# Expert stage of a ViT block: runs of four first and four second layers on TensorE, three PSUM bank pairs and two single banks, four weighings and then four additions on VectorE

## The chip, the core and the metric

The kernel runs on one core of one Trainium2 chip. The metric is device time in microseconds, the median of several executions. One more execution was taken with the hardware profiler, and every row below is from it.

## What is computed

128 images of 14 x 14 patches are turned into 197 tokens of 64 numbers each (196 patches and a class token), go through one attention layer, and then through a mixture of eight experts, of which each token uses its best two. The expert part of the reference, which this change is about, is:

```
logits = jnp.einsum('bsd,de->bse', xn, Wr) + br
top_vals, top_idx = jax.lax.top_k(logits, K)
w = jax.nn.softmax(top_vals, axis=-1)
w_full = jnp.einsum('bsk,bske->bse', w, jax.nn.one_hot(top_idx, E, dtype=w.dtype))
for e in range(E):
    h = jax.nn.gelu(jnp.einsum('bsd,dh->bsh', xn, W1[e]) + b1[e], approximate=False)
    y_e = jnp.einsum('bsh,hd->bsd', h, W2[e]) + b2[e]
    y = y + y_e * w_full[..., e, None]
```

The kernel computes all eight experts for every token and multiplies by `w_full`, which is zero for the six experts that a token does not use.

## The kernel before

Four images make a "quad": 32 quads, each a tile of 128 partitions (two images of 64 features, one above the other) by T = 394 columns (two images of 197 tokens, side by side). Stage one runs over the quads and does patch embedding, attention and routing. It leaves `h1_store` and `xn2_store` in SBUF and the routing weights in DRAM (`w_rows`). Stage two, the expert stage, runs over the quads again. The change is in stage two. The only thing that it does to stage one is to give some of its tiles (`sq1_hi` and its three fellows, `xn`, `z`) places in SBUF that stage two uses again.

The programs of the engines are written out by hand, one after the other, with semaphores between them; no planner moves anything. For expert e of quad u in stage two:

- TensorE, `first_layer` (L488): two matmuls, one per half of the partitions (64 rows each), into a pair of PSUM banks, `z1_banks[e % 2]`. There are two pairs.
- ScalarE, `gelus` (L615): one instruction that reads both banks of the pair and writes `gelu[e % 4]`.
- TensorE, `second_layer` (L496): two matmuls of 128 rows and 64 output partitions each, into one bank, `y_bank[e % 4]`. There are four such banks.
- VectorE, `weigh_expert` (L864): adds the bias, multiplies by the routing weight, writes `weighted[e % 2]`.
- VectorE, `add_expert` (L880): adds that to `result`, one expert after the other, each addition waiting for the one before.

TensorE's order (`quad`) is two first layers, two second layers, two first layers, and so on, the first layers being two experts ahead. A first layer waits for the GELU that frees its bank pair, a second layer for the GELU of its input (`gelu_ready`) and for the weighing that frees its bank (`weighted_ready`). VectorE alternates: weigh expert e, add expert e - 1. SyncE loads the routing weights of quad u + 2 (`wb`) when quad u is weighed, and stores `result` when it is summed. GpSimd copies the input `x2` of quad u + 2 when the first layers of quad u are done.

Of the kernel before, what the change touches and what calls it, by code (L numbers as in the profile page):

```python
# [5 lines left out]
def vit_block_program(nc, x, tok_w, columns, wq, wk, w1, b1, wr, br, w2, b2, mats, priority, w_rows, out):  # L6
# [7 lines left out]
    ALU = mybir.AluOpType  # L14
# [25 lines left out]
    with ctx:  # L40
# [65 lines left out]
        sq1_hi, sq1_lo, sq2_hi, sq2_lo = (sb(name, [P, T], f32r) for name in ("sq1_hi", "sq1_lo", "sq2_hi", "sq2_lo"))  # L106
        xn = [sb(f"xn{p}", [P, T]) for p in range(2)]
        z = [sb(f"z{p}", [P, T]) for p in range(2)]
# [96 lines left out]
        with ExitStack() as early:  # L205
            def sb_early(name, shape):
                return early.enter_context(nc.sbuf_tensor(name, shape, f32))
# [4 lines left out]
            probsT = [sb_early(f"probsT{b}", [C, 2, N]) for b in range(2)]  # L212

# [3 lines left out]
        gelu = [sb(f"gelu{b}", [P, 2, T]) for b in range(4)]  # L217
        weighted = [sb(f"weighted{b}", [P, T]) for b in range(2)]
        result = [sb(f"result{p}", [P, T]) for p in range(2)]

        z1_banks = [psum[:, 0:2, :], psum[:, 2:4, :]]
        y_bank = banks[4:8]
# [21 lines left out]
        with nc.Block() as block:  # L244
# [68 lines left out]
            def _(pe):  # L313
# [168 lines left out]
                def first_layer(u, p, e):  # L482
                    if e == 0:
                        pe.wait_ge(x2_ready, u + 1)
                    wait(pe, gelu_ready, E * u + e - 1)
                    for half in range(2):
                        a, b = D * half, D * half + D
                        last = nc.tensor.matmul(z1_banks[e % 2][:, half, 0:T], w1_gamma[a:b, e, :], x2[p][a:b, :],  # L488
                                                start=True, stop=True)
                    last.then_inc(z1_done, 1)  # L490

                def second_layer(u, p, e):
                    pe.wait_ge(gelu_ready, E * u + e + 1)
                    wait(pe, weighted_ready, E * u + e - 3)
                    for half in range(2):
                        last = nc.tensor.matmul(y_bank[e % 4][D * half:D * half + D, 0:T], w2_sb[:, e, :],  # L496
                                                gelu[e % 4][:, half, :], start=True, stop=True)
                    last.then_inc(y_done, 1)

                def quad(u, p, has_next, _):  # L500
                    for e in range(0, E, 2):
                        for d in range(2):
                            if e + 2 < E:
                                first_layer(u, p, e + 2 + d)
                            elif has_next:
                                first_layer(u + 1, 1 - p, d)
                        for d in range(2):
# [9 lines left out]
                first_layer(0, 0, 0)  # L517
                first_layer(0, 0, 1)
# [3 lines left out]
            def _(act):  # L522
# [89 lines left out]
                def gelus(u, p, e):  # L612
                    act.wait_ge(z1_done, E * u + e + 1)
                    wait(act, y_done, E * u + e - 3)
                    nc.scalar.activation(gelu[e % 4][:, :, :], z1_banks[e % 2][:, :, 0:T], ACT.Gelu,  # L615
                                         bias=b1_full[:, e:e + 1]).then_inc(gelu_ready, 1)

                def quad(u, p, has_next, _):
                    for e in range(E):
                        if e + 2 < E:  # L620
                            gelus(u, p, e + 2)
# [388 lines left out]
```

## Time and profile before

| | us |
|---|---|
| median of 3 runs | 861.68 (857.94 to 862.9) |
| the profiled execution, whole | 862.83 |
| its span, first to last instruction | 861.03 |
| TensorE (matmul) busy | 827.8, 96% |
| VectorE busy | 630.1, 73% |
| ScalarE busy | 506.0, 59% |
| GpSimd busy | 136.8, 16% |

The span is a part of the execution's own time: 1.80 us lie around it. Stage one takes the first 461.9 us; the expert stage takes the rest. Busy shares say how full an engine is over the whole span, not what waits for it: the parts of the profile that show an order in time (the chain that ended last, the timeline) say that.

### The profile page before, as it was taken

What the parts mean: (1) busy time and instruction counts of PE and PEld (TensorE: products, weight loads), DVE (VectorE), ACT (ScalarE), POOL (GpSimd) and SP (SyncE); (2) the same over time, 40 slices, a digit from 0 to 9 for tenths busy, and PEclk for the clock granted to TensorE, in tenths of its full rate; (3) what the DMA queues carried; (4) which work ended last, traced back from release to release, by engine and by line L of the source; (5) the groups of instructions that cost most, each with busy time, mean ns of one, the idle gap of its engine ahead of it and who ended that gap; (6) DMA issues with size and microseconds to landing.
All of it is one profiled execution on the core that took longest, in us unless ns stands there. A gap on an engine that the chain in (4) does not pass through costs nothing.

```text
span 861.0 us, 16890 instructions
## 1 busy us (share of the span) xinstructions
PE 827.8 (96%) x5014; PEld 403.9 (47%) x5014; DVE 630.1 (73%) x1427; ACT 506.0 (59%) x1162; POOL 136.8 (16%) x188
## 2 busy tenths in 40 slices
PE   5999999999999999999985999999999999999997
PEld 2455555555555555555553333333333333333332
DVE  1477788878878787787864677777777777777776
ACT  1376666666766766666643555555555555555554
POOL 0122222323223232232312000000000000000000
PEclk9899999999999999999955999999999999999999
DMA  9455455364453554544070366777667876777662
GB/s 359 168 211 205 147 211 189 149 230 163 179 222 139 203 207 145 212 178 162 5 152 5 75 146 146 147 169 153 146 142 148 169 150 144 146 150 169 147 145 65
DMA packets 54144, 137.78 MB, mean 160 GB/s; under 512 B 12256, under 2 KB 49504, under 8 KB 50144
## 3 DMA queue, kind: packets, MB, share of 16 engines
q1 hardware_dynamic: 54112, 137.38, 56.8%
q8 instruction: 17, 0.28, 0.1%
q14 instruction: 15, 0.12, 0.0%
HBM read 130.10 MB, written 7.26 MB: 160 GB/s over the span
## 4 chain that ended last, share of the span: by engine, by line
PE 94%; DVE 3%; ACT 1%; issue 1%; DMA 1%; DVEq 0%; SPq 0%; ACTq 0%
PE psum L488 23%; PE psum L496 22%; PE psum L334 16%; PE psum L384 7%; PE psum L372 6%; PE psum L398 6%; PE psum L442 3%; PE psum L467 3%; PE psum L457 2%; PE psum L419 2%; PE psum L409 1%; PE psum L431 1%; PE psum L420 1%; PE psum L432 1%; DMA xt<-x_in 1%
## 5 line engine op out<-in xcount | busy, mean ns | idle before, releaser
L615 ACT ACTIVATE gelu<-psum,b_full 128x788 f32<-128x788 f32 x256 | 220.9, 913 | 163.5 <-PE psum L488 163.5
L864 DVE SCALAR_TENSOR_TENSOR weighted<-psum,b_sb,wb 128x394 f32<-128x394 f32 x256 | 160.7, 628 | 100.4 <-PE psum L496 87.0
L488 PE MATMUL psum<-x,w_gamma 64*128 64x394 f32 x1024 | 207.0, 523 | 5.3 <-ACT gelu L615 5.0
L496 PE MATMUL psum<-gelu,w_sb 128*64 128x394 f32 x1024 | 198.8, 510 | 0.0
L334 PE MATMUL psum<-xt,tok_w_sb 128*64 128x392 f32 x768 | 156.4, 518 | 6.7 <-DMA xt<-x_in 6.7
L488 PEld LDWEIGHTS psum<-x,w_gamma 64*128 64x128 f32 x1024 | 89.2, 188 | 120.5 <-ACT gelu L615 81.5
L880 DVE TENSOR_TENSOR result<-weighted,result 128x394 f32<-128x394 f32 x224 | 125.4, 560 | 0.1
L496 PEld LDWEIGHTS psum<-gelu,w_sb 128*64 128x64 f32 x1024 | 62.4, 136 | 120.7 <-issue 88.1
L541 ACT ACTIVATE probs<-psum,nmax 99x197 f32<-99x197 f32 x256 | 108.3, 430 | 3.2 <-DVE nmax L748 3.2
L748 DVE TENSOR_REDUCE nmax<-psum 99x2 f32<-99x394 f32 x128 | 69.4, 563 | 50.0 <-PE psum L372 50.0
L917 POOL TENSOR_TENSOR probs<-probs,rsums 99x394 f32<-99x394 f32 x64 | 55.7, 871 | 207.7 <-DVE rsums L753 207.7
L384 PEld LDWEIGHTS psum<-mats_sb,probs 99*99 99x99 f32 x512 | 54.2, 173 | 46.9 <-issue 38.4
L334 PEld LDWEIGHTS psum<-xt,tok_w_sb 128*64 128x64 f32 x768 | 48.6, 139 | 56.4 <-issue 51.6
L939 POOL COPY x<-xn_store 128x394 f32 (+1 forms) x32 | 16.4, 515 | 342.8 <-PE psum L488 342.8
L384 PE MATMUL psum<-mats_sb,probs 99*99 99x99 f32 x512 | 70.5, 273 | 0.0
L550 ACT COPY probsT<-psum 99x394 f32<-99x394 f32 x64 | 31.2, 487 | 59.9 <-PE psum L384 59.9
L398 PE MATMUL psum<-probsT,xnT 98*64 98x197 f32 (+1 forms) x512 | 59.7, 356 | 1.0 <-issue 0.7
L372 PE MATMUL psum<-xn,z 64*99 64x197 f32 x512 | 60.6, 357 | 0.0
L765 DVE COPY probsT<-psum 99x394 f32<-99x394 f32 x64 | 36.1, 564 | 25.1 <-PE psum L384 25.1
L609 ACT ACTIVATE stat<-xc 128x394 f32<-128x394 f32 x32 | 17.1, 534 | 62.5 <-DVE xc L853 62.5
L541 ACT ACTIVATION_READ_ACCUMULATOR probs<-psum,nmax 99x1 f32 x256 | 53.4, 209 | 0.0
L372 PEld LDWEIGHTS psum<-xn,z 64*99 64x99 f32 x512 | 38.7, 167 | 18.7 <-issue 18.5
(92 smaller groups left out, 809.2 us busy)
## 6 DMA issues: line engine op xcount, KB each, us to landing
xt<-x_in SPq DMA_DIRECT2D x31, 2352.0 KB, 8.8
wb<-w_rows SPq DMA_DIRECT2D x64, 788.0 KB, 9.6
tokens_out<-result SPq DMA_DIRECT2D x32, 197.0 KB, 8.6
xt<-x_in SPq DMA_DIRECT2D x3, 784.0 KB, 6.4
w_rows<-w_turned SPq DMA_DIRECT2D x48, 16.0 KB, 6.3
h_store<-w_in SPq DMA_DIRECT2D x1, 512.0 KB, 6.1
w_sb<-w_in SPq DMA_DIRECT2D x1, 256.0 KB, 10.7
tok_w_sb<-tok_w_in SPq DMA_DIRECT2D x1, 192.0 KB, 2.3
```

The source lines that it names most:

```text
L334: last = nc.tensor.matmul(tok_bank[D * half:D * half + D, 0:2 * PATCHES], tok_w_sb[:, c, :], xt_now[:, c, half, :], start=(c == 0), stop=( ...
L372: last = nc.tensor.matmul(s_bank[half][0:C, c * N:c * N + N], z[p][a:b, s:s + C], xn[p][a:b, k * N:k * N + N], start=True, stop=True)
L384: last = nc.tensor.transpose(pT_bank[half][0:C, o0:o0 + C], probs[half][:, ic, START[jc]:START[jc] + C], identity[0:C, 0:C])
L398: last = nc.tensor.matmul(pv_bank[D * half:D * half + D, k * N:k * N + N], xnT[p][0:ROWS[jc], k, jc, D * half:D * half + D], probsT[half][ ...
L488: last = nc.tensor.matmul(z1_banks[e % 2][:, half, 0:T], w1_gamma[a:b, e, :], x2[p][a:b, :], start=True, stop=True)
L496: last = nc.tensor.matmul(y_bank[e % 4][D * half:D * half + D, 0:T], w2_sb[:, e, :], gelu[e % 4][:, half, :], start=True, stop=True)
L541: last = nc.scalar.activation(probs[half][:, c, :], s_bank[half][0:C, c * N:c * N + N], ACT.Exp, bias=nmax[:, q, c:c + 1], accum_out=psums ...
L615: nc.scalar.activation(gelu[e % 4][:, :, :], z1_banks[e % 2][:, :, 0:T], ACT.Gelu, bias=b1_full[:, e:e + 1]).then_inc(gelu_ready, 1)
L748: nc.vector.tensor_reduce(nmax[:, q, :], s_bank[half][0:C, 0:T].rearrange("p (c n) -> p c n", c=2), axis=AX.X, op=ALU.max, negate=True).th ...
L864: nc.vector.scalar_tensor_tensor(weighted[e % 2][:, :], y_bank[e % 4][:, 0:T], b2_sb[:, e:e + 1], wb[p][:, e, :], ALU.add, ALU.mult)\
L880: nc.vector.tensor_tensor(result[p][:, :], weighted[e % 2][:, :], base, ALU.add).then_inc(sum_ready, 1)
L917: nc.gpsimd.tensor_tensor(probs[half][:, :, :], probs[half][:, :, :], rsums[:, q, :].unsqueeze(2).to_broadcast([C, 2, N]), ALU.mult)\
```

## The change

TensorE now does four first layers in a row and then four second layers (`GROUP` is 4). First layers run four experts ahead. To allow this, the eight PSUM banks are divided anew: three pairs for the first layers (`z1_banks[e % 3]`) and two single banks for the second layers (`y_bank[e % 2]`), where there were two pairs and four banks. There are eight `gelu` tiles (one per expert) for four, and four `weighted` tiles for two. VectorE weighs four experts in a row and then adds four. The waits follow: a second layer now waits for the weighing two experts before it, where it waited for the one four before. SBUF for the larger tiles comes from laying some tiles of stage one in the memory that stage two reuses; those lines are left out of the diff.

```diff
--- before.py
+++ after.py
         wb = [sb(f"wb{p}", [P, E, T]) for p in range(2)]
-        gelu = [sb(f"gelu{b}", [P, 2, T]) for b in range(4)]
-        weighted = [sb(f"weighted{b}", [P, T]) for b in range(2)]
+        gelu = [sb(f"gelu{e}", [P, 2, T]) for e in range(E)]
+        weighted = [sb(f"weighted{b}", [P, T]) for b in range(4)]
         result = [sb(f"result{p}", [P, T]) for p in range(2)]
 
-        z1_banks = [psum[:, 0:2, :], psum[:, 2:4, :]]
-        y_bank = banks[4:8]
+        GROUP = E // 2
+        z1_banks = [psum[:, 0:2, :], psum[:, 2:4, :], psum[:, 4:6, :]]
+        y_bank = banks[6:8]
 
         x2_ready = sem("x2_ready")
         z1_done = sem("z1_done")
@@ -482,29 +484,29 @@
                 def first_layer(u, p, e):
                     if e == 0:
                         pe.wait_ge(x2_ready, u + 1)
-                    wait(pe, gelu_ready, E * u + e - 1)
+                    wait(pe, gelu_ready, E * u + (e - 2 if e > 2 else min(e, 1) - 1))
                     for half in range(2):
                         a, b = D * half, D * half + D
-                        last = nc.tensor.matmul(z1_banks[e % 2][:, half, 0:T], w1_gamma[a:b, e, :], x2[p][a:b, :],
+                        last = nc.tensor.matmul(z1_banks[e % 3][:, half, 0:T], w1_gamma[a:b, e, :], x2[p][a:b, :],
                                                 start=True, stop=True)
                     last.then_inc(z1_done, 1)
 
                 def second_layer(u, p, e):
                     pe.wait_ge(gelu_ready, E * u + e + 1)
-                    wait(pe, weighted_ready, E * u + e - 3)
+                    wait(pe, weighted_ready, E * u + e - 1)
                     for half in range(2):
-                        last = nc.tensor.matmul(y_bank[e % 4][D * half:D * half + D, 0:T], w2_sb[:, e, :],
-                                                gelu[e % 4][:, half, :], start=True, stop=True)
+                        last = nc.tensor.matmul(y_bank[e % 2][D * half:D * half + D, 0:T], w2_sb[:, e, :],
+                                                gelu[e][:, half, :], start=True, stop=True)
                     last.then_inc(y_done, 1)
 
                 def quad(u, p, has_next, _):
-                    for e in range(0, E, 2):
-                        for d in range(2):
-                            if e + 2 < E:
-                                first_layer(u, p, e + 2 + d)
+                    for e in range(0, E, GROUP):
+                        for d in range(GROUP):
+                            if e + GROUP < E:
+                                first_layer(u, p, e + GROUP + d)
                             elif has_next:
                                 first_layer(u + 1, 1 - p, d)
-                        for d in range(2):
+                        for d in range(GROUP):
                             second_layer(u, p, e + d)
 
 
@@ -514,8 +516,8 @@
                 pe.wait_ge(h1_ready, NQ)
                 pe.wait_ge(xc2_ready, NQ)
                 pe.wait_ge(expert_weights_loaded, 16 * 3)
-                first_layer(0, 0, 0)
-                first_layer(0, 0, 1)
+                for e in range(GROUP):
+                    first_layer(0, 0, e)
                 quads(pe, quad)
 
             @block.scalar
@@ -611,21 +613,21 @@
 
                 def gelus(u, p, e):
                     act.wait_ge(z1_done, E * u + e + 1)
-                    wait(act, y_done, E * u + e - 3)
-                    nc.scalar.activation(gelu[e % 4][:, :, :], z1_banks[e % 2][:, :, 0:T], ACT.Gelu,
+                    wait(act, y_done, E * u + e - 7)
+                    nc.scalar.activation(gelu[e][:, :, :], z1_banks[e % 3][:, :, 0:T], ACT.Gelu,
                                          bias=b1_full[:, e:e + 1]).then_inc(gelu_ready, 1)
 
                 def quad(u, p, has_next, _):
                     for e in range(E):
-                        if e + 2 < E:
-                            gelus(u, p, e + 2)
+                        if e + GROUP < E:
+                            gelus(u, p, e + GROUP)
                         elif has_next:
-                            gelus(u + 1, 1 - p, e + 2 - E)
+                            gelus(u + 1, 1 - p, e + GROUP - E)
 
                 steps(act, step)
                 act.preload_act_table_set("gelu_and_others")
-                gelus(0, 0, 0)
-                gelus(0, 0, 1)
+                for e in range(GROUP):
+                    gelus(0, 0, e)
                 quads(act, quad)
 
             @block.vector
@@ -860,15 +862,15 @@
                         else:
                             dve.wait_ge(wb_loaded[p], 16 * (u - p) + 32)
                     dve.wait_ge(y_done, E * u + e + 1)
-                    wait(dve, sum_ready, E * u + e - 1)
-                    nc.vector.scalar_tensor_tensor(weighted[e % 2][:, :], y_bank[e % 4][:, 0:T], b2_sb[:, e:e + 1],
+                    wait(dve, sum_ready, E * u + e - 3)
+                    nc.vector.scalar_tensor_tensor(weighted[e % 4][:, :], y_bank[e % 2][:, 0:T], b2_sb[:, e:e + 1],
                                                    wb[p][:, e, :], ALU.add, ALU.mult)\
                         .then_inc(weighted_ready, 1)
 
                 def add_expert(u, p, e):
-                    dve.wait_ge(weighted_ready, 8 * u + e + 1)
+                    dve.wait_ge(weighted_ready, E * u + e + 1)
                     if e > 0:
-                        dve.wait_ge(sum_ready, 8 * u + e)
+                        dve.wait_ge(sum_ready, E * u + e)
                         base = result[p][:, :]
                     else:
                         if isinstance(u, int):
@@ -877,21 +879,19 @@
                             dve.wait_ge(out_stored[p], 8 * (u - p))
                         dve.wait_ge(h1_ready, u + 1)
                         base = h1_store[:, u, :]
-                    nc.vector.tensor_tensor(result[p][:, :], weighted[e % 2][:, :], base, ALU.add).then_inc(sum_ready, 1)
-
-                def quad(u, p, has_next, _):
-                    for e in range(E):
-                        weigh_expert(u, p, e)
-                        if e > 0:
-                            add_expert(u, p, e - 1)
-                        elif not (isinstance(u, int) and u == 0):
-                            add_expert(u - 1, 1 - p, E - 1)
+                    nc.vector.tensor_tensor(result[p][:, :], weighted[e % 4][:, :], base, ALU.add).then_inc(sum_ready, 1)
+
+                def quad(u, p, *_):
+                    for e in range(0, E, GROUP):
+                        for d in range(GROUP):
+                            weigh_expert(u, p, e + d)
+                        for d in range(GROUP):
+                            add_expert(u, p, e + d)
 
                 steps(dve, step, {-1: set_up_attention})
                 for batch in range(BATCHES - 2, BATCHES):
                     turn_weights(batch)
                 quads(dve, quad)
-                add_expert(NQ - 1, 1, E - 1)
 
             @block.gpsimd
             def _(pool):
```

On TensorE, the end of the program (last quad), before. Names: `x_1` is the quad's input, `gelu` and `psum` the tiles above; x4 is two layers of two matmuls.

```order
L496 MATMUL psum<-gelu,w_sb 64x394 x4
L488 MATMUL psum<-x_1,w_gamma 128x394 x4
L496 MATMUL psum<-gelu,w_sb 64x394 x4
L488 MATMUL psum<-x_1,w_gamma 128x394 x4
L496 MATMUL psum<-gelu,w_sb 64x394 x8
```

The same place on TensorE now:

```order
L498 MATMUL psum<-gelu,w_sb 64x394 x8
L490 MATMUL psum<-x_1,w_gamma 128x394 x8
L498 MATMUL psum<-gelu,w_sb 64x394 x16
```

The runs are twice as long, and the last run of second layers has eight experts for four.

On VectorE, the end of the program before:

```order
L864 SCALAR_TENSOR_TENSOR weighted0<-psum,b2_sb,wb1 128x394 [waits sum_ready,y_done]
L880 TENSOR_TENSOR result1<-weighted1,result1 128x394 [waits sum_ready,weighted_ready]
L864 SCALAR_TENSOR_TENSOR weighted1<-psum,b2_sb,wb1 128x394 [waits sum_ready,y_done]
L880 TENSOR_TENSOR result1<-weighted0,result1 128x394 [waits sum_ready,weighted_ready]
L880 TENSOR_TENSOR result1<-weighted1,result1 128x394 [waits sum_ready,weighted_ready]
```

The same place on VectorE now:

```order
L866 SCALAR_TENSOR_TENSOR weighted0<-psum,b2_sb,wb1 128x394 [waits sum_ready,y_done]
L866 SCALAR_TENSOR_TENSOR weighted1<-psum,b2_sb,wb1 128x394 [waits sum_ready,y_done]
L866 SCALAR_TENSOR_TENSOR weighted2<-psum,b2_sb,wb1 128x394 [waits sum_ready,y_done]
L866 SCALAR_TENSOR_TENSOR weighted3<-psum,b2_sb,wb1 128x394 [waits sum_ready,y_done]
L882 TENSOR_TENSOR result1<-weighted0,result1 128x394 [waits sum_ready,weighted_ready]
L882 TENSOR_TENSOR result1<-weighted1,result1 128x394 [waits sum_ready,weighted_ready]
L882 TENSOR_TENSOR result1<-weighted2,result1 128x394 [waits sum_ready,weighted_ready]
L882 TENSOR_TENSOR result1<-weighted3,result1 128x394 [waits sum_ready,weighted_ready]
```

The four weighings stand together ahead of the four additions, where each weighing had an addition behind it.

## Rows read from the trace of the kernel before

**Rows 1.** Windows view, expert stage: length, busy us (instructions) by engine, clock, DMA, GB/s.
```profile
500.00:840.00 340.00, 340.00 (x1816) 133.05 (x1816) 250.71 (x456) 195.26 (x227) 14.43 (x28) 1.00 0.72 152
```

**Rows 2.** Chain that ended last, in the expert stage: start us, us, what.
```profile
600.37 1.47 PE psum L496 x8
601.84 1.52 PE psum L488 x8
603.37 1.47 PE psum L496 x8
```

**Rows 3.** Timeline, TensorE: start, length, what, count [idle before <- what ended it].
```profile
600.30 0.20 PEld L496 LDWEIGHTS psum<-gelu,w_sb 128*64 128x64 f32 x4 [0.56 <-issue]
...
600.68 0.14 PEld L496 LDWEIGHTS psum<-gelu,w_sb 128*64 128x64 f32 x2 [0.19 <-ACT gelu L615]
601.01 0.14 PEld L496 LDWEIGHTS psum<-gelu,w_sb 128*64 128x64 f32 x2 [0.19 <-issue]
...
601.77 0.96 PEld L488 LDWEIGHTS psum<-x,w_gamma 64*128 64x128 f32 x8 [0.61 <-ACT gelu L615]
601.77 1.59 PE L488 MATMUL psum<-x,w_gamma 64*128 64x394 f32 x8
...
603.30 0.20 PEld L496 LDWEIGHTS psum<-gelu,w_sb 128*64 128x64 f32 x4 [0.56 <-issue]
603.30 1.54 PE L496 MATMUL psum<-gelu,w_sb 128*64 128x394 f32 x8
...
604.77 0.60 PE L488 MATMUL psum<-x,w_gamma 64*128 64x394 f32 x2
```

**Rows 4.** Timeline in narrow windows, single passes: last of second layers, then of first layers.
```profile
601.34 0.50 PE L496 MATMUL psum<-gelu,w_sb 128*64 128x394 f32 x2
602.21 0.19 PEld L488 LDWEIGHTS psum<-x,w_gamma 64*128 64x128 f32 x2
602.54 0.19 PEld L488 LDWEIGHTS psum<-x,w_gamma 64*128 64x128 f32 x2
602.87 0.50 PE L488 MATMUL psum<-x,w_gamma 64*128 64x394 f32 x2
```

**Rows 5.** Timeline, TensorE, the last run of second layers.
```profile
852.16 2.87 PE L496 MATMUL psum<-gelu,w_sb 128*64 128x394 f32 x16
```

**Rows 6.** Timeline, VectorE and ScalarE, same stretch as rows 3.
```profile
601.23 0.63 DVE L864 SCALAR_TENSOR_TENSOR weighted<-psum,b_sb,wb 128x394 f32<-128x394 f32 x1 [0.69 <-PE psum L496]
...
601.77 0.56 DVE L880 TENSOR_TENSOR result<-weighted,result 128x394 f32<-128x394 f32 x1
602.44 0.63 DVE L864 SCALAR_TENSOR_TENSOR weighted<-psum,b_sb,wb 128x394 f32<-128x394 f32 x1
602.83 1.72 ACT L615 ACTIVATE gelu<-psum,b_full 128x788 f32<-128x788 f32 x2 [1.35 <-PE psum L488]
```

**Rows 7.** Chain, start of stage two: a GELU releases a first layer's weight load.
```profile
469.02 0.93 ACT gelu L615
469.94 0.04 issue
469.99 1.02 PE psum L488
```

**Rows 8.** Chain in stage one: VectorE releases TensorE through a sequencer's wait.
```profile
41.80 0.58 DVE probsT L765
42.38 0.14 issue
42.52 0.69 PE psum L398 x5
```

**Rows 9.** Timeline, end of the program: the last weighing, the last two additions.
```profile
856.71 0.63 DVE L864 SCALAR_TENSOR_TENSOR weighted<-psum,b_sb,wb 128x394 f32<-128x394 f32 x1
857.26 1.23 DVE L880 TENSOR_TENSOR result<-weighted,result 128x394 f32<-128x394 f32 x2
```

**Rows 10.** Timeline, the start of stage two, TensorE.
```profile
469.99 3.00 PE L488 MATMUL psum<-x,w_gamma 64*128 64x394 f32 x8 [5.00 <-ACT gelu L615]
...
472.92 2.89 PE L496 MATMUL psum<-gelu,w_sb 128*64 128x394 f32 x8
475.74 1.70 PE L488 MATMUL psum<-x,w_gamma 64*128 64x394 f32 x8
```

**Rows 11.** Windows view as rows 1, between the stages and just after.
```profile
440.00:475.00 35.00, 22.93 (x98) 13.42 (x94) 17.28 (x47) 13.79 (x33) 7.60 (x12) 0.50 0.26 47
475.00:480.00 5.00, 5.00 (x28) 1.97 (x24) 3.56 (x7) 1.90 (x3) 0.00 (x0) 0.90 0.17 20
```

More of the change, by code:

```diff
@@ L104, in vit_block_program @@
         stat2 = sb("stat2", [P, T])
-        sq1_hi, sq1_lo, sq2_hi, sq2_lo = (sb(name, [P, T], f32r) for name in ("sq1_hi", "sq1_lo", "sq2_hi", "sq2_lo"))
-        xn = [sb(f"xn{p}", [P, T]) for p in range(2)]
-        z = [sb(f"z{p}", [P, T]) for p in range(2)]
         nmax = sb("nmax", [C, 4, 2])
@@ L205, in vit_block_program, with sb_early @@
         with ExitStack() as early:
-            def sb_early(name, shape):
-                return early.enter_context(nc.sbuf_tensor(name, shape, f32))
+            def sb_early(name, shape, dt=f32):
+                return early.enter_context(nc.sbuf_tensor(name, shape, dt))
             xt = [sb_early(f"xt{p}", [P, KC, 2, 2 * PATCHES]) for p in range(2)]
@@ L212, in vit_block_program @@
             probsT = [sb_early(f"probsT{b}", [C, 2, N]) for b in range(2)]
+            sq1_hi, sq1_lo, sq2_hi, sq2_lo = (
+                sb_early(name, [P, T], f32r) for name in ("sq1_hi", "sq1_lo", "sq2_hi", "sq2_lo"))
+            xn = [sb_early(f"xn{p}", [P, T]) for p in range(2)]
+            z = [sb_early(f"z{p}", [P, T]) for p in range(2)]
         x2 = [sb(f"x2_{p}", [P, T]) for p in range(2)]
         wb = [sb(f"wb{p}", [P, E, T]) for p in range(2)]
-        gelu = [sb(f"gelu{b}", [P, 2, T]) for b in range(4)]
-        weighted = [sb(f"weighted{b}", [P, T]) for b in range(2)]
+        gelu = [sb(f"gelu{e}", [P, 2, T]) for e in range(E)]
+        weighted = [sb(f"weighted{b}", [P, T]) for b in range(4)]
         result = [sb(f"result{p}", [P, T]) for p in range(2)]
-        z1_banks = [psum[:, 0:2, :], psum[:, 2:4, :]]
-        y_bank = banks[4:8]
+        GROUP = E // 2
+        z1_banks = [psum[:, 0:2, :], psum[:, 2:4, :], psum[:, 4:6, :]]
+        y_bank = banks[6:8]
         x2_ready = sem("x2_ready")
```

## The prediction

> **What bounds the kernel now.** I read the page's busy times first, then the windows view of the expert stage, then the chain that ended last, and last the timeline of a few microseconds of that stage. In the windows view TensorE is busy for all of the 340 us between 500 and 840, at the full clock (2.4 GHz), with VectorE at 251 us and ScalarE at 195 us [rows 1]. The chain agrees: it runs along TensorE alone, first layers (L488) and second layers (L496) in turn, 1.52 and 1.47 us for two experts, and nothing between them [rows 2]. So the stage costs TensorE's own time, 3.00 us for two experts (from 601.77 to 604.77), 12.0 us a quad [rows 3]. The question is what these 3.00 us hold, and whether TensorE stays the only bound.
>
> The starts of single passes tell. Inside a run of one kind, the next pass comes after 0.33 us: 600.68, 601.01, 601.34 for second layers, 602.21, 602.54, 602.87 for first layers [rows 3, 4]. Around a change of kind it takes longer: 601.34 to 601.77 is 0.43, and the pass after it comes 0.44 later (602.21); 602.87 to 603.30 is 0.43, and then 0.38 (to 603.68). Eight passes at 0.331 would be 2.65 us, so two changes of kind (one each way) cost 3.00 - 2.65 = 0.35 us. That a run without a change doesn't pay it is seen in the last 16 records, two runs' worth of second layers in one: 2.87 us, which is 0.38 + 6 x 0.33 + 0.50 for the last pass [rows 5]. The Trainium skill (TensorEngine Tiling (Array Packing), Tiling Modes, Key Properties) says that changing the tiling mode drains TensorE; first layers are 64 rows by 128 columns and second layers 128 by 64, so by that rule the same cost is expected, and the trace agrees.
>
> **What the change removes.** Runs of four halve the changes. For four experts there is one pair of changes for two: -0.35 us. There are about 62 such spans in the steady part (two a quad, the ends apart), so up to -22 us, if TensorE never waits.
>
> **What it adds: a wait in each run of second layers.** With two single banks, the third second layer of a run (S2) needs the weighing of the first (S0), the fourth (S3) that of the second (S1). Count from the first weight load of S0. Its second pass is at 0.38, S1's passes are at 0.71 and 1.04. A pass is over 0.50 after its start [rows 4], so S0 is done at 0.88. VectorE starts 0.05 after the end (600.68 + 0.50, then 601.23) and takes 0.63 [rows 6]: weighed at 1.56. S2's pass would be at 1.37, with its weight load at 1.04. It can't be: the load waits for the weighing.
>
> The price of that release on TensorE is not in the expert stage of this trace, as no second layer waits for a weighing there. Two rows bound it. Where the waiting instruction carries the wait, as at 469.94, it is 0.04 [rows 7]. Where the wait stands on a sequencer instruction ahead, VectorE's end to the first matmul is 0.14 [rows 8]; that is the form that most second layers have for `weighted_ready`. I take 0.125, near the latter, since 0.14 holds a little of the load itself. Then S2's load starts at 1.56 + 0.125 = 1.69. A load that nothing hides delays its pass by 0.05 (0.38 against 0.33), so the pass counts from 1.74 where it would be 1.37: 0.36 us lost. With a handoff of 0.045 it would be 0.28.
>
> S3 needs S1's weighing: S1 done at 1.54, VectorE free since 1.47 and starting at 1.59, weighed at 2.22, released at 2.35, ready at 2.40. Its natural time is now 1.74 + 2 x 0.33 = 2.40: no further loss, but also no slack.
>
> **First layers.** With three pairs, the fourth of a run (F3) needs the GELU of the first. F0 is done at 0.44 + 0.50 = 0.93; ScalarE starts 0.13 later (602.21 + 0.50, then 602.83 [rows 4, 6]), a GELU takes 0.91 and follows another by 0.81 (1.72 for two). So it is over at 1.98 and F3's load starts at 2.02, its pass at 2.02 + 0.10 = 2.12 (0.10 is the bare load, 0.44 against 0.33) for 2.09: 0.035 lost. Four GELUs take 3.4 us of a 6.05 us span, so ScalarE doesn't become the bound.
>
> **VectorE.** Four weighings start at 0.93, 1.59, 2.6 and 3.3 of the span. The four additions stand behind them and follow each other by 0.67, as each waits for the one before (1.23 for two is 0.67 + 0.56 [rows 9]): 3.8 to 6.4. The next weighing is due at 6.05 + 0.93 = 6.98. The additions lie under the first layers, with 0.6 us to spare. If that slack went, S0's weighing would be late and S2 with it, one for one. Loads of `wb` and stores of `result` are started by the same counts as before, and a whole quad (12 us) ahead, so neither queue becomes late.
>
> **Sum of a span.** With the stall unrounded: -0.352 + 0.359 + 0.035 = +0.042 us; times 62, +2.6 us. What the longer runs save, the bank wait takes back.
>
> **The ends.** At the start, TensorE has to wait for the first GELU until 469.99, 5.00 us idle, at 1.2 GHz [rows 10, 11]. Now three first layers instead of two fit in front of it. The clock is back at about 476 (its mean is 0.90 from 475 to 480, after 0.50); till then the old order does four layers and reaches its next at 475.74, the new one does four without a change and is 0.3 us further. One layer of work (0.66 at the full clock) and the saved changes make -0.9 us. At the end the last quad has eight second layers in a row. Its fifth weighing stands behind four additions, so it starts at 3.25 + 0.54 + 3 x 0.67 + 0.54 = 6.3 after S0, S6 begins at 7.1, S7 is done at 8.6, and the last four additions stand after the last weighing, where one did: the result is summed at 11.7. The old order needs 6.33 us from S4 to the last sum (852.16 to 858.49 [rows 5, 9]); the new one from S4 (at 3.4) 8.3. That is +2.0. Both ends together: +1.1 us.
>
> **Against the time.** The profiled execution took 862.83 us; 862.83 + 2.6 + 1.1 = 866.5. It lies 1.15 above the median of the runs shown, so I forecast 865.4 us for the median, +0.4%. A measurement of this kernel can tell about 0.5% (4.3 us) from no change, so this is "no change", on its slow side.
>
> **Rivals.** (1) Slower: the release on TensorE is dearer. Each 0.01 us in the handoff is 0.64 us of time (64 runs), so above 0.135 the change is slower by more than 0.5%. For it: the sequencer's wait holds back the weight loads and matmuls of both halves, and at 42.52 even the first matmul was 0.14 away [rows 8]; S3 has no slack. Against: part of the 0.14 is the load. At 0.17 it is +6.6 us, 868.3. (2) Faster: VectorE frees the bank sooner than the end of its record (its next instruction starts 0.54 after a weighing for 0.63, 601.77 against 601.23 [rows 6]), so that the stall is 0.09 shorter, and the handoff is 0.045: 0.28 - 0.09 = 0.19 lost in a span; with 64 runs it is -6.8 us, 854.9. With only one of the two it is -1.4 us, 860.3, still no change. Against both at once: an addition waits for the record's end of the one before. (3) The banks don't hold TensorE at all and only F3's loss stays: 62 x (-0.352 + 0.035) + 1.1 = -18.6 us, 843.1. For it, TensorE would have to be able to start S2 0.3 us before S0 is weighed, which the waits forbid; it stays for the case that I misread which bank is waited for. The drain rule by itself gives this result. The same page of the Trainium skill (Performance Considerations, PSUM Bottleneck) speaks against it: tiling speeds up TensorE, not the emptying of PSUM, and by that the weighing sets the pace; the sum above is that case. (4) The stalls, 0.36 us in 6.05, bring the clock down to 1.2 GHz in places. Against: the low clock in this trace stands where TensorE was busy for 22.9 of 35 us [rows 11], far less than 94%. Every 10 us of such a stretch would lose 5 us.
>
> **Chances.** No change (within 0.5%): 0.50. That case holds handoffs from 0.00 to 0.135. Slower by more than 0.5%: 0.38, of which the dear handoff (1) is 0.34 and the clock (4) 0.04. Faster by more than 0.5%: 0.12, of which (2) is 0.08 and (3) 0.04. The range: 858.5 on the low side, which is the cheap handoff (860.3) less a little of what the shown runs spread; 869.5 on the high side, a handoff of 0.17 (868.3) with the same. It leaves out the full gain, most of (2) and the clock.
>
> **What would show it.** In the profile after: passes at 0.33 in runs of four, changes of kind at half their number; in each run of second layers one hole before the fifth pass, with the VectorE weighing as its releaser, and the interval there 0.33 + 0.36 = 0.69 us; no such hole at the seventh; a hole of 0.04 before F3; VectorE's additions done before the next weighing is due; a quad of 12.08 us for 12.00. If a quad takes 11.3 us, the bank wait was no wait; if 12.2 or more, the handoff was too cheap in my sum. If the hole lies before the first second layer of a run, VectorE was late, and my slack of 0.6 us was wrong.

## The result, and the profile after

| us | before | changed |
|---|---|---|
| median (lowest to highest), 9 runs each | 861.68 (856.73 to 864.99) | 871.52 (865.11 to 873.5) |
| profiled execution, its span | 862.83, 861.0 | 873.5, 871.6 |
| stage two in the profile, first expert matmul to the end | 399.0 | 407.2 |
| four experts in the loop over the quads | 6.00 | 6.12 |

The changed kernel is slower: the ratio is 1.0116, 95% interval [1.0084, 1.0147]. That is +1.2% where +0.4% was forecast, 2 us above the range. Stage two accounts for 8.15 us of the difference of the two profiled executions. The rest (2.4 us) is where stage two begins, 462.0 and 464.4 us. Over all kernels run here, whose stage one does the same work, that start lay between 456.5 and 464.5, whatever the kernel, so I do not count it as an effect of the change. For this reason I compare kernels below by the length of stage two and by the starts of TensorE's passes. The passes are the firmer of the two: in the kernels that begin stage two like the changed one, the time from the first expert matmul to the first second layer alone lay between 12.9 and 14.6 us (changed 13.8), so a difference of a microsecond or so in the length of stage two can lie there.

The page after, its chain by engine and three of its groups (L498 are the second layers, L490 the first):

```profile
PE 88%; DVE 8%; issue 2%; ACT 1%; DMA 1%; DVEq 0%; SPq 0%; ACTq 0%
...
L866 DVE SCALAR_TENSOR_TENSOR weighted<-psum,b_sb,wb 128x394 f32<-128x394 f32 x256 | 159.1, 628 | 72.7 <-PE psum L498 69.5
L498 PE MATMUL psum<-gelu,w_sb 128*64 128x394 f32 x1024 | 197.6, 505 | 15.3 <-DVE weighted L866 15.3
L490 PE MATMUL psum<-x,w_gamma 64*128 64x394 f32 x1024 | 193.6, 518 | 4.0 <-ACT gelu L617 3.7
```

The second layers (L498) now have 15.3 us of idle time before them, all of it released by VectorE's weighing. Before, they had none:

```profile
L496 PE MATMUL psum<-gelu,w_sb 128*64 128x394 f32 x1024 | 198.8, 510 | 0.0
```

The windows view of the expert stage, columns as in [rows 1]:

```profile
500.00:820.00 320.00, 309.26 (x1678) 121.47 (x1676) 244.67 (x420) 174.99 (x210) 13.40 (x26) 1.00 0.70 148
```

TensorE was busy all the time [rows 1]; now it stands for 10.7 of 320 us, at a clock still full. The chain in a quad's first and second run of second layers, which answers to [rows 2]:

```profile
600.49 0.84 PE psum L498 x4
601.32 0.03 issue
601.35 0.04 DVEq L95
601.39 0.04 issue
601.43 0.64 DVE weighted L866
602.07 0.14 issue
602.21 1.54 PE psum L498 x8
603.75 2.89 PE psum L490 x16
606.65 0.47 PE psum L498
...
606.65 0.84 PE psum L498 x4
607.48 0.02 issue
607.51 0.64 DVE weighted L866
608.15 0.14 issue
608.28 1.54 PE psum L498 x8
```

Both runs do two layers, wait for the weighing of the first, and do the other two. They are not equal. In the second run the weighing starts 0.02 + 0.03 after TensorE's end (the 0.02 is "issue"); in the first, a step of VectorE's sequencer (DVEq) lies between, and it starts 0.08 us later. L95 is the line of the helper that issues waits. The timeline of the same stretch, which answers to [rows 3, 6]:

```profile
601.43 1.29 DVE L866 SCALAR_TENSOR_TENSOR weighted<-psum,b_sb,wb 128x394 f32<-128x394 f32 x2 [0.67 <-PE psum L498]
...
602.18 0.23 PEld L498 LDWEIGHTS psum<-gelu,w_sb 128*64 128x64 f32 x4 [0.91 <-ACT gelu L617]
602.21 1.54 PE L498 MATMUL psum<-gelu,w_sb 128*64 128x394 f32 x8 [0.25 <-DVE weighted L866]
...
606.58 1.54 PE L498 MATMUL psum<-gelu,w_sb 128*64 128x394 f32 x8
607.51 1.29 DVE L866 SCALAR_TENSOR_TENSOR weighted<-psum,b_sb,wb 128x394 f32<-128x394 f32 x2 [0.59 <-PE psum L498]
608.28 1.54 PE L498 MATMUL psum<-gelu,w_sb 128*64 128x394 f32 x8 [0.16 <-DVE weighted L866]
```

The last pass before each hole, in narrow windows, to set against [rows 4]:

```profile
601.46 0.50 PE L498 MATMUL psum<-gelu,w_sb 128*64 128x394 f32 x2
...
607.62 0.50 PE L498 MATMUL psum<-gelu,w_sb 128*64 128x394 f32 x2
```

So the interval over the hole is 602.21 - 601.46 = 0.75 us in a quad's first run, and 608.28 - 607.62 = 0.66 in its second. Read in this way over the loop, the intervals from pass to pass (ns, medians; the last is the change of kind) are:

| | second layers | sum, us | first layers | sum, us |
|---|---|---|---|---|
| before, runs of two | 382 331 331 431 | 1.474 | 435 331 331 428 | 1.524 |
| changed, runs of four | 382 331 331 **751 or 663** 353 331 331 **459** | 3.225 | 435 331 331 331 331 331 **375** 427 | 2.892 |

That is 6.117 us a span of four experts, where I had 6.040, and 12.23 a quad.

The loop holds 28 of the 32 quads. The first two and the last two stand outside it, and their waits count against constants instead of a register. There the changed kernel's own interval over the hole is mostly 0.718 us in a quad's first run (0.663 in its second), and the one before F3 is 331. Over the whole stage a span takes 6.113 us on average.

### The profile page after: what moved, and what is told of

It reads as the page before. It is cut to its first block, busy times and chain, and to the rows that moved or that the text cites. A ratio compares the mean times of both kernels' runs of the same rounds, so it can differ in the third digit from the quotient of the medians.

```text
span 871.6 us, 16886 instructions
## 1 busy us (share of the span) xinstructions
PE 824.4 (95%) x5014; PEld 405.4 (47%) x5014; DVE 646.4 (74%) x1427; ACT 499.3 (57%) x1162; POOL 136.8 (16%) x188
## 4 chain that ended last, share of the span: by engine, by line
PE 88%; DVE 8%; issue 2%; ACT 1%; DMA 1%; DVEq 0%; SPq 0%; ACTq 0%
PE psum L490 21%; PE psum L498 17%; PE psum L336 16%; PE psum L386 7%; PE psum L374 6%; PE psum L400 6%; DVE weighted L866 5%; PE psum L444 3%; PE psum L469 3%; PE psum L459 2%; PE psum L421 2%; PE psum L411 1%; PE psum L433 1%; PE psum L422 1%; PE psum L434 1%
## 5 line engine op out<-in xcount | busy, mean ns | idle before, releaser
L617 ACT ACTIVATE gelu<-psum,b_full 128x788 f32<-128x788 f32 x256 | 214.2, 918 | 173.0 <-PE psum L490 173.0
L498 PE MATMUL psum<-gelu,w_sb 128*64 128x394 f32 x1024 | 197.6, 505 | 15.3 <-DVE weighted L866 15.3
L490 PE MATMUL psum<-x,w_gamma 64*128 64x394 f32 x1024 | 193.6, 518 | 4.0 <-ACT gelu L617 3.7
L882 DVE TENSOR_TENSOR result<-weighted,result 128x394 f32<-128x394 f32 x224 | 127.4, 569 | 20.0
L490 PEld LDWEIGHTS psum<-x,w_gamma 64*128 64x128 f32 x1024 | 90.4, 190 | 105.7 <-issue 41.3
L498 PEld LDWEIGHTS psum<-gelu,w_sb 128*64 128x64 f32 x1024 | 60.4, 135 | 144.7 <-ACT gelu L617 85.9
L374 PEld LDWEIGHTS psum<-xn,z 64*99 64x99 f32 x512 | 38.7, 167 | 18.8 <-issue 18.6
## 6 DMA issues: line engine op xcount, KB each, us to landing
w_sb<-w_in SPq DMA_DIRECT2D x1, 256.0 KB, 10.7
```

The source lines that it names most:

```text
L374: last = nc.tensor.matmul(s_bank[half][0:C, c * N:c * N + N], z[p][a:b, s:s + C], xn[p][a:b, k * N:k * N + N], start=True, stop=True)
L490: last = nc.tensor.matmul(z1_banks[e % 3][:, half, 0:T], w1_gamma[a:b, e, :], x2[p][a:b, :], start=True, stop=True)
L498: last = nc.tensor.matmul(y_bank[e % 2][D * half:D * half + D, 0:T], w2_sb[:, e, :], gelu[e][:, half, :], start=True, stop=True)
L617: nc.scalar.activation(gelu[e][:, :, :], z1_banks[e % 3][:, :, 0:T], ACT.Gelu, bias=b1_full[:, e:e + 1]).then_inc(gelu_ready, 1)
L882: nc.vector.tensor_tensor(result[p][:, :], weighted[e % 4][:, :], base, ALU.add).then_inc(sum_ready, 1)
```

## The experiments

The ratio is always to the kernel before, run beside it, with the 95% interval; it is estimated from all executions of both, and so is not just the quotient of the two medians that stand ahead of it. Runs 7 and 8 have two executions, the others six to twelve. Line numbers in the views are those of each run's own kernel. "Stage two" is the length as in the table above (before 399.0, changed 407.2).

**1. The new places in SBUF alone.** The kernel before, with the change's placement of `sq1_hi` and its fellows, `xn` and `z`, eight `gelu` tiles and four `weighted` ones; the order is the old one.

> The kernel before with only the change's memory: the six kinds of stage-one tiles laid where stage two reuses them, eight gelu and four weighted tiles allotted (of which it uses four and two). Theory A (all of the loss lies in the order and the banks of stage two): ratio to before 1.000, both stages as before. Rival R2 (part of the measured 1.0116 is stage one, which began stage two 2.4 us later in the profile after): about 1.003, with the first expert matmul near 464.4 us in every profile.

Measured: 862.74 for 862.55, ratio 1.0002 [0.9969, 1.0035], stage two 398.5. The placement costs nothing.

**2. The changed kernel with runs of two.**

```diff
-        GROUP = E // 2
+        GROUP = 2
```

> The changed kernel with GROUP 2 for 4: runs of two first and two second layers, two weighings and two additions, but still three pairs and two single banks. Theory A: the bank of a second layer is then free long before, so no hole, changes of kind at the old number, 3.00 us for two experts, ratio 1.000. Rival R1 (two single banks cost something by themselves, whatever the runs): a hole stays before second layers, ratio above 1.005.

Measured: 861.42 for 862.55, ratio 1.0004 [0.9976, 1.0033], stage two 397.9, and the intervals of the kernel before to the nanosecond. The timeline, TensorE:

```profile
599.98 1.54 PE L498 MATMUL psum<-gelu,w_sb 128*64 128x394 f32 x8
601.45 1.59 PE L490 MATMUL psum<-x,w_gamma 64*128 64x394 f32 x8
```

With three pairs and two banks but runs of two nothing stands. The two single banks cost nothing by themselves; it takes the runs of four to make TensorE wait for them.

**3. The release on TensorE: its GELU wait taken out of the way.** The wait for all four GELUs is made once per run, so that a second layer has one wait left, which the weight load can carry.

```diff
-                    pe.wait_ge(gelu_ready, E * u + e + 1)
+                    if e % GROUP == 0:
+                        pe.wait_ge(gelu_ready, E * u + e + GROUP)
```

> The changed kernel, TensorE waiting for gelu_ready once per run of second layers (for the last of the four) instead of at each. The third and fourth then have one wait, for the weighing, which the weight load can carry itself. Theory A: the release costs 0.045 us instead of 0.12 and the two halves start together again: the hole shrinks from 0.66/0.75 to about 0.56/0.65, the change to first layers from 0.46 to 0.43, 0.10 us a span of four experts, -6.3 us against the change: ratio to before 1.004. Rival R3 (the form of TensorE's wait is no cost, the bank is freed late): no change, 1.0116.

Measured: 864.91 for 862.55, ratio 1.0035 [1.0005, 1.0065], stage two 401.6. The chain at a hole:

```profile
609.36 0.64 DVE weighted L867
610.00 0.04 issue
610.04 1.54 PE psum L499 x8
```

The release is 0.04 where it was 0.14. The intervals over the hole become 0.658 and 0.570, the next is 382, and the change of kind is back at 431: 0.09 us less in a span, and 5.6 of the 8.15 us are gone. This prices the form of the wait on TensorE.

**4. A shorter weighing.** `weigh_expert` and `add_expert` work on 197 of the 394 columns. The kernel leaves out the expert part of the other 197, which keep the residual by one copy a quad.

> The changed kernel with weighings and additions of the first 197 of the 394 columns only; the other columns keep the residual alone, so a part of the computation is left out. Theory A: a weighing takes about 0.42 us for 0.63, and the hole in each run of second layers shrinks by just that, 0.21 us, -13 us against the change: ratio to before 0.996. Rival R1 (the long runs lose on TensorE by themselves) or R4 (the bank wait is bound by something other than the weighing's length): ratio stays near 1.012.

Measured: 856.62 for 862.55, ratio 0.993 [0.9898, 0.9963], stage two 391.4. In the timeline the weighing takes 0.21 us less:

```profile
600.47 0.42 DVE L866 SCALAR_TENSOR_TENSOR weighted<-psum,b_sb,wb 128x197 f32<-128x197 f32 x1 [1.69 <-PE psum L498]
```

The intervals over the hole are 0.546 and 0.459, shorter by 0.20. The weighing's length goes into the hole one for one. Over 62 spans that is 12.6 of the 15.8 us by which stage two is shorter than in the changed kernel; 2.3 more lie behind the start of the last run of second layers (9.6 us to the last sum, for 11.9), which is why it fell further than expected.

**5. Unrolled quads, to take the register out of the waits.**

```diff
-            first = 2 + (NQ - 4) % UNROLL
-            for u in range(first):
+            for u in range(NQ - 2):
...
-            with engine.Fori(0, (NQ - 2 - first) // UNROLL) as i:
-                for k in range(UNROLL):
-                    quad(UNROLL * i + first + k, k % 2, True, True)
```

> The changed kernel with the quads of stage two written out one after the other, no loop, so that every wait is on a constant. Theory A with its second part (where a count stands in a register, VectorE's wait for y_done moves to a sequencer instruction and the weighing starts 0.13 us after TensorE's end, not 0.05, in every second run; ScalarE's GELU likewise, which costs 0.04 us at the fourth first layer): all holes 0.66 us as in the first quads of the profile after, a span of four experts 6.03 us for 6.11, -5 us against the change, ratio to before 1.006. Rival R5 (every second hole is longer because of other work in these quads, the copy of x2 or the transfers of wb): holes go on alternating between 0.66 and 0.75, ratio 1.0116.

Measured: 870.75 for 862.05, ratio 1.0101 [1.0059, 1.0143], stage two 405.8. This missed. The interval before F3 does go back to 331. But the holes still differ, 0.719 and 0.664: a quad's first weighing waits for three things (`wb`, `y_done`, `sum_ready`), and with constants it still starts 0.055 later than the second run's. I could have had this before the run: the expectation takes the holes of the changed kernel's first quads as 0.66, but they are 0.718 and 0.663. And every 48.8 us there is a longer hole, whose chain is:

```profile
506.70 0.04 DVEq L95
506.74 0.40 issue
507.14 0.64 DVE weighted L862
507.78 0.14 issue
507.92 1.54 PE psum L494 x8
```

Here the weighing starts 0.40 us late, while VectorE waits for nothing that the profile shows. What this is stays open. With both, a span takes 6.10 us on average, where 6.03 was expected.

**6. The loop kept, all such waits moved to the start of a run.** As 3, and on VectorE (ScalarE's `y_done` wait likewise):

```diff
+                    if e % GROUP == 0:
+                        wait(dve, sum_ready, E * u + e)
                     dve.wait_ge(y_done, E * u + e + 1)
-                    wait(dve, sum_ready, E * u + e - 3)
```

> The changed kernel, with the waits that are true all through a run taken once at its start on all three engines (gelu_ready on TensorE, sum_ready on VectorE, y_done on ScalarE), so that each instruction on the short path has one wait and carries it. Theory A: holes 0.57 us in all runs, 0.33 before the fourth first layer, a span of 5.94 us for 6.00 before and 6.11 with the change; times 62, plus 1.1 for the ends: -2.7 us against before, ratio 0.997. Rival R5: every second hole stays at 0.65, ratio 1.001 or above.

Measured: 860.96 for 862.05, ratio 0.9991 [0.9962, 1.0019], stage two 397.8. The chain at a hole of a quad's first run:

```profile
608.55 0.84 PE psum L499 x4
609.38 0.03 issue
609.41 0.64 DVE weighted L869
610.05 0.04 issue
610.09 1.54 PE psum L499 x8
```

The step of VectorE's sequencer is gone, the interval over the hole is 0.572 in both runs of every quad of the loop, and F3 follows at 331. This also settles rival R5: the copy of `x2` and the transfers of `wb` are as they were, and the two runs no longer differ. A quad's first weighing still has its three waits; what has changed is that `y_done`, the one that ends last, is now the one that the instruction carries. Nor does a count from a register by itself force the dear form, since in the loop these waits still count against one. A span takes 5.94 us in the loop. All of the change's loss there was thus in the form of its waits. What is left of the hole (0.29 us of the run) eats most of what the changes of kind save. In the quads outside the loop the intervals are 0.64 to 0.67; why they stay longer there is open.

**7. VectorE in the old order.** Weigh e, add e - 1, with the rest of the change.

> The changed kernel on TensorE and ScalarE, VectorE in the old order (weigh, add, weigh, add). Theory A: the second weighing of a run stands behind an addition, 0.54 us later, so the fourth second layer waits too, by 0.4 us: a second hole of about 0.75 us, +25 us against the change, ratio to before 1.04. Rival R6 (VectorE's new order is itself a cost, and only the number of banks counts): ratio 1.01 or less, one hole.

Measured: 887.11 for 862.05, ratio 1.0294 [1.0236, 1.0352], stage two 426.0. In the timeline an addition now stands between the weighings:

```profile
606.12 0.63 DVE L866 SCALAR_TENSOR_TENSOR weighted<-psum,b_sb,wb 128x394 f32<-128x394 f32 x1 [2.28 <-PE psum L498]
606.66 0.56 DVE L882 TENSOR_TENSOR result<-weighted,result 128x394 f32<-128x394 f32 x1
```

The hole before S2 stays as it was and a second one, an interval of 0.662, opens before S3. I had 0.75 for it, hence 1.04. It costs 0.35 us a span, 22 us in all, and the end of the program is 2 us shorter. The new order of VectorE is what keeps S3 free.

**8. Two bank pairs and four single banks.** The banks moved to the second layers' side.

> Runs of four as in the change, but with the old division of the banks, two pairs and four single banks. Theory A: no hole in the second layers; instead the third first layer waits for the first GELU of its run (hole of 1.0 us for 0.33) and the fourth for the second (0.5 for 0.33), 0.85 us a span, which is more than the 0.35 that the saved changes give and the 0.42 that the single banks cost: +31 us against before, ratio 1.036. Rival: TensorE's runs of four lose by themselves, so a hole stays in the second layers too.

Measured: 896.4 for 862.05, ratio 1.0402 [1.0347, 1.0456], stage two 431.1. The timeline, TensorE:

```profile
507.62 1.59 PE L490 MATMUL psum<-x,w_gamma 64*128 64x394 f32 x8
509.64 1.74 PE L490 MATMUL psum<-x,w_gamma 64*128 64x394 f32 x8 [0.43 <-ACT gelu L617]
511.32 2.87 PE L498 MATMUL psum<-gelu,w_sb 128*64 128x394 f32 x16
```

The second layers' 16 matmuls run through in one row, but the third first layer of a run now waits for a GELU, with an interval of 0.93 us. The restart after it and a smaller wait at the fourth bring the run of first layers to 3.70 us, where it takes 2.85 without waits. The hole moved to where it is dearer.

**9. A shorter end.** As 6, and the last quad weighs and adds in turn.

> hoist_all, and in the last quad VectorE weighs and adds in turn as before the change. Theory A: the last run of second layers then isn't held behind four additions and only one addition follows the last weighing, about 2 us less than hoist_all: stage two 395.8 us for its 397.8, ratio to before 0.997. Rival: the end of the program is limited by the eight second layers on two banks whatever VectorE's order, so 1 us or less.

Measured: 858.8 for 862.5, ratio 0.9958 [0.9928, 0.9988], stage two 395.5 for 397.8 in 6: 2.4 us less. Of these, 1.6 lie behind the start of the last run of second layers (10.3 us to the last sum, for 11.9); 0.7 lie before the first second layer, which the edit does not touch. The end's term was real, at 1.6 us here, where my sum had +2.0.

**10. Two more banks for the second layers, borrowed.** As 9. S2 and S3 write into the banks of the third pair, which is read out by then; F3 uses the first pair again. The counts of the waits follow the banks; only the lines on the banks are shown.

```diff
-        z1_banks = [psum[:, 0:2, :], psum[:, 2:4, :], psum[:, 4:6, :]]
-        y_bank = banks[6:8]
+        z1_banks = [psum[:, 0:2, :], psum[:, 2:4, :], psum[:, 4:6, :], psum[:, 0:2, :]]
+        y_bank = banks[6:8] + banks[4:6]
```

> hoist_tail, with four banks for the second layers although the first layers keep three pairs: the third and fourth second layer of a run write into the two banks of the third pair, which the GELU of the run before has freed by then (about 0.75 us after the run begins, needed at 1.04), and which the next run's third first layer needs back 0.2 us after the fourth weighing. Theory A: no hole anywhere, passes at 0.33 us throughout both runs, a span of 2.80 + 2.85 = 5.65 us for 6.00 before; times 62 is -21.6, plus 1 for the ends: ratio to before 0.976. Rival R1 (long runs on TensorE bring a cost that the holes only hid): more than 5.75 us a span, ratio above 0.982. A second way to miss: VectorE or the transfers of wb become the bound, seen as a hole before the first or third second layer.

Measured: 842.45 for 862.5, ratio 0.9783 [0.9741, 0.9825], stage two 378.5. The chain, and the windows view, columns as in [rows 1]:

```profile
599.76 1.65 PE psum L495 x10
601.41 2.80 PE psum L509 x16
604.21 1.85 PE psum L495 x9
```

```profile
500.00:820.00 320.00, 320.00 (x1816) 140.11 (x1814) 266.10 (x454) 188.71 (x227) 14.65 (x28) 1.00 0.76 162
```

TensorE never stands, and a span takes 5.65 us.

**11. The borrowed banks alone,** on the changed kernel, its waits in the form they have there, with the counts that the new banks need.

> The changed kernel with nothing but the shared banks: the third and fourth second layer of a run write into the third pair of the first layers. The waits stay one or two per instruction, as in the change, and VectorE's order in the last quad too. Theory A: no hole in the second layers, whatever the form of the waits, since none is on the short path there; 0.04 us stays before the fourth first layer; a span of 2.80 + 2.89 = 5.69 us for 6.11; times 62, -26 us against the change: ratio to before 0.982. Rival R7 (the form of the waits costs TensorE time even where nothing has to wait for them): 5.75 us a span or more, ratio above 0.985.

Measured: 844.31 for 863.39, ratio 0.9772 [0.9734, 0.9809], stage two 382.0, half a per cent better than expected. The chain shows two full runs without a hole:

```profile
600.14 2.80 PE psum L506 x16
602.93 2.89 PE psum L495 x16
605.83 0.47 PE psum L506
```

Only the 375 before F3 is left of the waits, a span of 5.69 us. The costly form of a wait costs little where its end is not what TensorE waits for: in run 6 moving them was worth 0.18 us of a span (6.12 to 5.94), between 11 and 10 it is 0.04 (5.69 to 5.65), all of it before F3. Versions 10 and 11 are the fastest of all, faster than both kernels.

## Why the prediction was wrong, step by step

**The bound and what the change removes** held. With the holes gone (10), runs of four save 5.996 - 5.645 = 0.351 us a span, where I had 0.352. The Trainium skill (TensorEngine Tiling (Array Packing), Tiling Modes, Key Properties) lets a change of mode drain TensorE; by that rule alone the kernel would be at rival (3)'s 843.1, 18.6 us below the median before. Run 11, where the banks no longer hold TensorE and F3's wait and the end are those of the change, is at 844.31, 19.1 below the kernel before beside it.

**The wait before S2** was there once a run, at the fifth pass, with the weighing as its releaser, as forecast. Run 4 shows that the weighing's length is in it one for one. No hole at S3: also right, and run 7 shows that it is VectorE's new order that makes it so. VectorE was never late for the next run (the change of kind from first to second layers is 427, before it was 428).

**The steps that failed are the sizes of three handoffs**, 0.076 us a span together. (A handoff is the time from the end of one engine's work to the start of what another engine was holding back for it.)
- "VectorE starts 0.05 after the end." This is so in every second run. In a quad's first run the weighing's waits, with the one for `wb` beside the other two and counts from a register, put a sequencer step between, and the start is 0.13 after the end. The interval over the hole is 0.751 instead of 0.663, 0.088 more in every other run: +0.044. I had the 0.05 from [rows 6] alone, from an expert whose wait was of the cheap form, and took it for all. The trace of before already shows the dear form, at the first expert of a quad:

```profile
606.30 1.54 PE L496 MATMUL psum<-gelu,w_sb 128*64 128x394 f32 x8
...
607.31 0.63 DVE L864 SCALAR_TENSOR_TENSOR weighted<-psum,b_sb,wb 128x394 f32<-128x394 f32 x1 [0.77 <-PE psum L496]
```

This weighing starts 1.01 us after its run of second layers began, the one at 601.23 in [rows 6] 0.93 after 600.30: 0.13 after the end of its layer for 0.05, and so in every quad between 500 and 820 us. There it cost nothing, as no second layer waited for it. Run 6 shows the cause: the moved waits make both holes equal.

- The release on TensorE "0.125". The first weight load comes 0.117 after the weighing's end and the first matmul 0.148, so this was right for the first half of a layer. The second half comes 0.035 later. It stays behind through the run: the cheaper hole of 0.663 is followed by 353 instead of 331 (sum 1.016, forecast 1.02, so -0.005), but the change of kind then takes 459 instead of 431: +0.028. Run 3, with the release at 0.04, brings the 431 back.
- F3's wait: 375 for 331, 0.044 where I had 0.035: +0.009. It is 0 in the changed kernel's own quads outside the loop, in unrolled quads (run 5) and with the waits moved (run 6), so this too is the form of a wait and not the GELU's time. Run 3, which moves TensorE's wait alone, leaves it at 374.

A span in the loop so costs +0.120 us instead of +0.042. Over the whole stage, with the quads outside the loop, it is +0.116 on average; 62 of them +7.2 instead of +2.6. A quad of 12.23 us is also what the prediction named as the sign of a handoff that was too cheap in its sum (12.2 or more). **The ends** I had at +1.1; 8.15 - 7.2 leaves +1.0. In the profile after the last run of second layers began at 857.15 and the last sum was done 11.9 us later (forecast 11.7).

**The rivals.** (1), the dearer release on TensorE, came only in part: 0.023 of the 0.076 us are TensorE's, and 0.044 are VectorE's start, which no rival named. I priced it at 0.17 in one handoff, 868.3 us; the 0.076 us more are worth 0.125 + 0.076, 0.20 in all. (2) needed the bank free before the weighing's record ends, and the cheap handoff. The load for S2 came 0.117 after that end in the changed kernel and 0.05 after it with the cheap form (run 6), never before it; run 6 loses 0.29 us in the hole, where the prediction had 0.28 for the cheap handoff alone. (3) didn't happen in the changed kernel. The same page of the Trainium skill (Performance Considerations, PSUM Bottleneck) has the emptying of PSUM as what tiling doesn't speed up, and runs 4 and 10 agree: the time follows the weighing, until more banks stand between. (4) didn't happen: the clock is 1.00 from 500 to 820 us with holes of 0.2 us.

**The range** was too narrow at its upper end for a reason that could have been seen: with no slack and the hole in 64 runs, each 0.01 us of a handoff is 0.64 us, and I had made only TensorE's handoff dearer, up to 0.17, while the trace of before holds VectorE's at both 0.05 and 0.13.

## What to carry to other kernels

Where a buffer's turnaround becomes the bound, the handoffs are part of it: read both of them, for each form of wait that occurs in a loop's body, and multiply. Before a run is lengthened, count the buffers that its last members need; banks that stand idle in the same phase for another purpose were worth more here than the cheaper waits (3.4% against 1.3%, from 1.0116 to 0.9772 and to 0.9991). And where a run has to wait, see that the wait that ends last is the one that the instruction carries; the others can stand once at the start of the run.

## What I had not expected of the hardware

- The same wait has two prices. On VectorE, 0.05 us from TensorE's end to the start where the instruction carries the wait that ends last, and 0.13 with a sequencer step ahead (0.105 with constants for three waits, by the hole's 0.719 against 0.664). On TensorE, 0.04 and 0.14.
- After a dear release the two halves of a layer stay 0.035 us apart, and this is paid at the next change of kind (459 for 431 ns), at the end of the run.
- In unrolled code the weighing starts 0.40 us late once in 48.8 us (four quads). The cause is open.
- Between the stages the granted clock differs from one execution to the next, whatever the kernel: from 430 to 445 us it is 0.50 (1.2 GHz) in some, 0.84 on average in others (run 3, for one), and stage two then begins at 456.5 to 456.8 us instead of 461.0 to 464.5. It is most of the ±4 us by which the runs of one kernel spread: beside the experiments, the kernel before took 856.1 to 858.4 us where its mean clock was 0.972 to 0.976, and 861.4 to 865.3 where it was 0.962 to 0.968, with nothing between.
